# A vision tower's last two turns written as one hand-ordered turn

## The diff under test

The two last turns become one, `tail`. `TAIL` gives PE's order over part 1 (mixer of the last pair), part 2 (experts of the pair before) and the new part 3 (experts of the last pair); ScalarE and VectorE get orders of their own, written out. In the tail the expert products go round the four K/V banks, and the down products of the experts (`md`) into the points bank, in three parts that each follow the hidden blocks they need. The recurrence's steps between DVE and ACT, and the gates, are made by halves of 512 columns. DVE takes the squares of the FFN's hidden values and the bias and ReLU of `mu1.*` of part 2. The choice of experts of part 3 is made by halves, and the last pair is stored by halves.

```diff
-LAST_SCHEDULE = [
...
+TAIL = [
+    (1, ["in0"]), (1, ["cena0"]), (2, ["cenm0"]), (2, ["cenm1"]), (1, ["vara0"]), (2, ["varm0"]), (1, ["in1"]),
+    (2, ["varm1"]), (1, ["cena1"]), (1, ["vara1"]), (2, ["route0", "route1"]), (1, ["k0", "v0", "r0"]),
+    (1, ["k1", "v1", "r1"]), (2, ["one0", "one1"]), (2, ["mu0.0", "mu0.1"]), (2, ["mu0.2", "mu0.3"]),
+    (2, ["md0:0"]), (2, ["mu0.4", "mu0.5"]), (2, ["mu0.6", "mu0.7"]), (2, ["md0:1"]), (2, ["mu1.0", "mu1.1"]),
+    (2, ["md0:2"]), (1, ["wo0", "wo1"]), (1, ["cenf0", "cenf1"]), (2, ["mu1.2", "mu1.3"]), (1, ["varf0", "varf1"]),
+    (2, ["md1:0"]), (1, ["gate0"]), (1, ["up0.0", "up0.1"]), (1, ["up0.2", "up0.3"]), (2, ["mu1.4"]),
+    (1, ["gate1"]), (1, ["dn0"]), (2, ["mu1.5"]), (1, ["up1.0", "up1.1"]), (1, ["up1.2", "up1.3"]),
+    (2, ["md1:1"]), (2, ["mu1.6", "mu1.7"]), (1, ["dn1"]), (3, ["cenm0"]), (2, ["md1:2"]), (3, ["varm0"]),
+    (3, ["cenm1"]), (2, ["out0"]), (3, ["route0"]), (3, ["varm1"]), (2, ["out1"]), (3, ["one0"]),
+    (3, ["mu0.0"]), (3, ["route1"]), (3, ["mu0.1", "mu0.2"]), (3, ["one1"]), (3, ["mu0.3", "mu0.4"]),
+    (3, ["md0:0"]), (3, ["mu0.5", "mu0.6", "mu0.7"]), (3, ["md0:1"]), (3, ["mu1.0", "mu1.1"]), (3, ["md0:2"]),
+    (3, ["mu1.2", "mu1.3"]), (3, ["out0"]), (3, ["mu1.4"]), (3, ["md1:0"]), (3, ["mu1.5", "mu1.6", "mu1.7"]),
+    (3, ["md1:1"]), (3, ["md1:2"]), (3, ["out1"]),
 ]
+MD_CHUNKS = ((0, 1, 2), (3, 4, 5), (6, 7))
+RING_BANKS, MD_BANK = (2, 3, 4, 5), 6
...
+        def bank_at(k):
+
+            return points_ps[:, :] if k == MD_BANK else kv_ps[:, k - 2, :] if k >= 2 else work_ps[:, k, :]
+
+        def groups(it):
+
+            return [range(PIECES // 2), range(PIECES // 2, PIECES)] if is_last(it) else [range(PIECES)]
...
+            def tail(it):
+
+
+                score(it - 1, TILES - 1)
+                attend(it - 1, TILES - 1)
+                mix_input(it, 0)
+                for h in range(2):
+                    moe_input(it, 2, h)
+                for h in range(2):
+                    take_logits(it, 2, h)
+                mix_input(it, 1)
+                choose(it, 2, (0, 1))
+                running_max(it)
+                running_sums(it)
+                mixed_sums(it)
+                mixed_exponent(it)
+                mixed(it)
+                add_mix(it)
+                rectify(it, "mu1.0")
+                rectify(it, "mu1.1")
+                add_moe(it, 2, 0)
+                rectify(it, "mu1.2")
+                rectify(it, "mu1.3")
+                ffn_input(it, 0)
+                ffn_input(it, 1)
+                gate_exponent(it, 0)
+                square_hidden(it, 0)
+                rectify(it, "mu1.4")
+                add_ffn(it, 0)
+                gate_exponent(it, 1)
+                rectify(it, "mu1.5")
+                square_hidden(it, 1)
+                rectify(it, "mu1.6")
+                rectify(it, "mu1.7")
+                add_ffn(it, 1)
+                moe_input(it, 3, 0)
+                add_moe(it, 2, 1)
+                take_logits(it, 3, 0)
+                choose(it, 3, (0,))
+                moe_input(it, 3, 1)
+                take_logits(it, 3, 1)
+                choose(it, 3, (1,))
+                add_moe(it, 3, 0)
+                add_moe(it, 3, 1)
```

More of the change, by code:

```diff
@@ L98, with on_ring, work_uses, tail_uses @@
 QUERIES_AT = (17, 1)
-LAST_SCHEDULE = [
[8 rows of a table removed]
-]
[L110 to L117, removed]
+TAIL = [
[13 rows of a table added]
+]
+MD_CHUNKS = ((0, 1, 2), (3, 4, 5), (6, 7))
+RING_BANKS, MD_BANK = (2, 3, 4, 5), 6
+def on_ring(part, name):
+    return part == 3 or part == 2 and name[0:3] not in ("cen", "var")
 ROUND = float(2 ** 23)
 GELU_CUBE = 0.044715
-def work_uses(schedule, parts):
-    names = [(part, name) for _, part, group in schedule if part in parts for name in group]
+def work_uses(parts):
+    names = [(part, name) for _, part, group in SCHEDULE if part in parts for name in group]
     return {key: n for n, key in enumerate(names)}, len(names)
+def tail_uses():
+    mixer, ring, sums = {}, {}, {}
+    for part, group in TAIL:
+        for use in group:
+            key = (part, use.split(":")[0])
+            if not on_ring(*key):
+                mixer[key] = len(mixer)
+            elif key[1][0:2] == "md":
+                sums.setdefault(key, (MD_BANK, len(sums)))
+            else:
+                ring[key] = (RING_BANKS[len(ring) % 4], len(ring) // 4)
+    return mixer, {**ring, **sums}
 class Signal:
@@ L179, in is_last, with position_of @@
         return isinstance(it, int) and it >= pairs
-    def kind_of(it):
-        return parts_of(it), is_last(it)
+    def position_of(it, key):
+        return tail_position[key] if is_last(it) else position[parts_of(it)][key]
     def uses_before(it):
         if not isinstance(it, int):
-            return (it - first_looped) * per_iteration[all_parts, False] + uses_before(first_looped)
-        return sum(per_iteration[kind_of(x)] for x in range(-1, it))
+            return (it - first_looped) * per_iteration[all_parts] + uses_before(first_looped)
+        return sum(per_iteration[parts_of(x)] for x in range(-1, it))
     def bank_of(it, part, name):
-        n = position[kind_of(it)][(part, name)]
+        if is_last(it) and on_ring(part, name):
+            return ring_banks[(part, name)]
+        n = position_of(it, (part, name))
         if isinstance(it, int):
@@ L312, in vit_kernel @@
         queries_ready = signal("queries_ready", 2)
-        bank_full = [signal(f"bank_full{k}") for k in range(2)]
-        bank_read = [signal(f"bank_read{k}") for k in range(2)]
+        bank_full = [signal(f"bank_full{k}") for k in range(MD_BANK + 1)]
+        bank_read = [signal(f"bank_read{k}") for k in range(MD_BANK + 1)]
         stds_a = signal("stds_a", 2)
@@ L399, in all_iterations @@
                     steps.restart(eng)
-            for it in range(last_looped + 1, pairs + 2):
+            for it in range(last_looped + 1, pairs + 1):
                 turn(it)
@@ L439, in store, with store_half @@
                                      ).then_inc(written.sem, 16)
+            def store_half(it, h):
+                was_read(sp, it, 3, f"out{h}")
+                for b in range(2):
+                    to = out[2 * (it - 1) + b, 1 + h * HALF:1 + (h + 1) * HALF, :].rearrange("(t p) c -> p t c", p=P)
+                    sp.dma_start(to, rm[:, cols(h)].rearrange("p (t b c) -> p t b c", t=TILES // 2, b=2)[:, :, b, :]
+                                 ).then_inc(written.sem, 16)
             def iteration(it):
@@ L632, in part2 @@
                         mm.then_inc(done, 1)
-                    if name == f"out{h}":
-                        bank, done = fill(pe, it, 2, f"out{h}", f"md{h}")
+                    if name.startswith(f"md{h}:"):
+                        chunk = MD_CHUNKS[int(name[-1])]
+                        if chunk[0] == 0:
+                            bank, done = fill(pe, it, part, f"md{h}", f"one{h}")
+                            pe.matmul(bank, w(W_B2), choice_t[:, cols(h)], start=True, stop=False)
+                        bank, done = bank_at(MD_BANK), bank_full[MD_BANK].sem
+                        for k in chunk:
+                            was_read(pe, it, part, f"mu{h}.{k}")
+                            mm = pe.matmul(bank, w(W_MD + k), moe_hidden[:, k, :], start=False,
+                                           stop=(k == 2 * BLOCKS - 1))
+                        if chunk[-1] == 2 * BLOCKS - 1:
+                            mm.then_inc(done, 1)
+                    if f"out{h}" in names:
+                        bank, done = fill(pe, it, part, f"out{h}", f"md{h}")
                         for t in range(4):
@@ L638, in part2 @@
                         mm.then_inc(done, 1)
+            def tail(it):
+                for part, names in TAIL:
+                    if part == 1:
+                        part1(it, names)
+                    else:
+                        if part == 2 and names[0] == "route0":
+                            pe.wait_ge(values_used.sem, values_used.at(it - 1, TILES))
+                            pe.wait_ge(points_copied.sem, points_copied.at(it - 1, PAIR_TILES))
+                        experts(it, part, names)
             def iteration(it):
+                if is_last(it):
+                    tail(it)
+                    return
                 for j in range(SLOTS):
@@ new lines, in gate, with experts @@
+            def gate(it, g):
+                at = spans(it)[g]
+                act.wait_ge(gate_exp_arg.sem, gate_exp_arg.at(it, g + 1))
+                act.activation(rs2[:, at], rs2[:, at], ACT.Exp, scale=-1.0).then_inc(gate_ready.sem, 1)
+            def experts(it, part, names):
+                run, name = run_of(it, part), names[0]
+                _, centre, square, _ = buffers_of(part)
+                for h in range(2):
+                    if f"cenm{h}" in names:
+                        if part == 3:
```

(138 more changed lines are left out.)

320 lines of the change are left out of this document (153 added, 167 removed), and 8 rows, old and new, of the table LAST_SCHEDULE.

## What the kernel has to compute

```python
# per pair of images; 32 images of 128x128 pixels, 64 channels, 1024 sampled tokens per image
q_feat  = bilinear_sample(feature_map, ref)                  # deformable sampling, 8 points per token
off     = gelu(layer_norm(q_feat @ W_o1)) @ W_o2 * 4.0
sampled = bilinear_sample(feature_map, ref + off * scale)
out     = softmax(q . (sampled W_k) / sqrt(dh)) (sampled W_v)
# "mixer": layer norms, k/v/r products, a running WKV recurrence over the tokens, then a gated FFN
x1 = x + (sigmoid(r) * wkv(w, u, k, v)) @ Wo
x2 = x1 + sigmoid(n @ Wr_ffn) * (relu(n @ Wk_ffn) ** 2 @ Wv_ffn)
# "experts": x = x + top-1 routed expert MLP of the normalised x (32 experts, 64 -> 16 -> 64), relu inside
```

## Where the time went without the edit

| what | value |
|---|---|
| median of 3 runs (lowest to highest) | 2797.33 us (2796.76 to 2797.5) |
| profiled execution: time, span | 2797.55 us, 2795.5 us |
| last K/V product ends (timeline) | 2636.5 us |
| PE busy, 2640-2660, 2660-2680, 2680-2700, 2700-2720 | 12.52, 16.16, 16.02, 19.42 us |
| PE busy, 2720-2740, 2740-2760, 2760-2780, 2780-2796 | 16.69, 13.72, 18.79, 9.41 us |
| granted clock in the same eight stretches | 0.97, 0.84, 0.84, 1.00, 1.00, 0.91, 1.00, 0.98 |
| PE's idle ahead of the last turn's two groups of down products (L628) | 0.87, 0.87 us |
| one product of 512 columns (two matmuls with float32 operands) at clock 1.00 | 1.02 us |
| one DVE operation of 128x512 on a PSUM bank | 0.68 to 0.69 us |

### Its profile

How to read it: one execution, slowest core, us unless ns; L and a number is a source line. 1 busy time by engine, 2 the same in 40 slices (tenths; PEclk the granted TensorE clock), 3 DMA queues, 4 the chain that set the end, 5 groups by cost and what they waited for, 6 DMA issues and landing times. The chain is left out here.

```text
span 2795.5 us, 34820 instructions
## 1 busy us (share of the span) xinstructions
PE 2395.1 (86%) x10680; PEld 1563.2 (56%) x10680; DVE 2397.9 (86%) x4013; ACT 1351.6 (48%) x2326; POOL 1975.5 (71%) x2052
## 2 busy tenths in 40 slices
PE   4688888888988888898889889889888988888887
PEld 3465655556555555655556565555546556555533
DVE  5899988999988989998998999889889988888741
ACT  2346454544644454464445446454544645444563
POOL 4777777777777777777777777777777777777400
PEclk8799999999999999999999999999999999999999
DMA  4343333434343343434334343434434344333200
GB/s 160 118 121 119 119 119 103 129 116 127 118 126 118 108 128 111 127 117 126 118 110 131 106 126 117 127 118 117 127 103 126 118 126 119 110 105 103 70 0 15
DMA packets 139228, 314.70 MB, mean 113 GB/s; under 512 B 68912, under 2 KB 69296, under 8 KB 134960
## 3 DMA queue, kind: packets, MB, share of 16 engines
q0 software_dynamic: 98304, 268.57, 33.1%
q1 hardware_dynamic: 40880, 45.58, 5.0%
HBM read 305.62 MB, written 8.40 MB: 112 GB/s over the span
## 5 line engine op out<-in xcount | busy, mean ns | idle before, releaser
L477 POOL DMA_INDIRECT gathered<-pixels,index x2048 | 1975.3, 965 | 649.5 <-issue 615.3
L533 PE MATMUL points_ps<-c_sb,weighed 128*128 128x128 f32 x4096 | 545.5, 291 | 227.4 <-DVE weighed L1069 226.9
L1069 DVE TENSOR_TENSOR weighed<-gathered,tables 128x1024 f32<-128x1024 f32 x512 | 600.9, 1215 | 120.5 <-DMA gathered<-pixels,index 118.9
L533 PEld LDWEIGHTS points_ps<-c_sb,weighed 128*128 128x128 f32 x4096 | 498.5, 151 | 335.3 <-DVE weighed L1069 283.0
L545 PE MATMUL kv_ps<-kv_sb,sampled_t 128*128 128x256 f32 x2048 | 472.4, 384 | 26.5 <-DVE products L1097 26.2
L727 ACT ACTIVATE sampled_t<-points_ps 128x512 f32<-128x512 f32 x256 | 153.2, 598 | 692.9 <-PE points_ps L533 692.8
L545 PEld LDWEIGHTS kv_ps<-kv_sb,sampled_t 128*128 128x128 f32 x2048 | 387.7, 192 | 111.8 <-DVE products L1097 40.5
L623 PE MATMUL work_ps<-nm,w_sb 128*128 128x512 f32 x544 | 289.2, 614 | 36.3 <-DVE xm L1267 35.3
L492 PE MATMUL work_ps<-hn,w_sb 128*128 128x512 f32 x544 | 271.6, 625 | 12.9 <-DVE hn L1123 10.7
L855 ACT ACTIVATE moe_hidden<-work_ps,v_sb 128x512 f32<-128x512 f32 x272 | 186.8, 687 | 161.9 <-PE work_ps L624 161.9
L1104 DVE TENSOR_REDUCE scores<-products 128x128 f32<-128x1024 f32 x128 | 246.9, 1929 | 0.0
(11 more groups left out here) (170 smaller groups left out, 3144.0 us busy)
## 6 DMA issues: line engine op xcount, KB each, us to landing
grid_px<-grid SPq DMA_DIRECT2D x32, 1024.0 KB
gathered<-pixels,index POOLq DMA_INDIRECT x2048
out<-rm SPq DMA_DIRECT2D x32, 256.0 KB
w_sb<-weights SPq DMA_DIRECT2D x1, 1984.0 KB, 9.5
moe_hidden<-consts SPq DMA_DIRECT2D x1, 512.0 KB, 10.4
attended<-cls SPq DMA_DIRECT2D x1, 512.0 KB, 11.9
c_sb<-consts SPq DMA_DIRECT2D x1, 192.0 KB, 5.1
w_sb<-weights SPq DMA_DIRECT2D x1, 192.0 KB, 5.1
```

What stands on the lines that cost most here:

```text
L477: pool.indirect_dma_start(gathered[:, n % RING, k * PATCH:(k + 1) * PATCH], None, pixels, bass.IndirectOffsetOnAxis(ap=index[:, n // TILES ...
L533: mm = pe.matmul(points_ps[:, j * P:(j + 1) * P], weighed[:, n % 2, at:at + 2 * C], ident, is_transpose=True, start=(q == 0), stop=(q == 3))
L1069: ins = dve.tensor_tensor(to[:, :, :, e, :], g[:, :, e, :, :], wt[:, :, e, :].unsqueeze(3).broadcast_to([P, HEADS // 2, 4, C]), ALU.mult)
```

## Measured

Faster: a run takes 0.86% less time than it did.

| | before | after |
|---|---|---|
| median (lowest to highest), 4 runs each | 2797.05 us (2796.61 to 2797.5) | 2772.66 us (2769.65 to 2773.89) |
| ratio to before, 95% interval | 1 | 0.9914 (0.9901 to 0.9926) |
| profiled execution: time, span | 2797.55 us, 2795.5 us | 2769.65 us, 2767.5 us |
| end of the last K/V product | 2636.5 us | 2632.8 us |
| from there to the end of the span | 159.0 us | 134.7 us |

The kernel became 24.4 us faster by the medians. The two profiled executions lie 27.9 us apart, but 3.7 us of that lies ahead of the last K/V product, where nothing was changed: over all eight profiles of this study that product ends between 2632.8 and 2636.5 us.

The account below looks back on a forecast made before the run. PE was taken to set the end, with only its idle (about 33 us) and slow-clock time behind the last sampling removable; gains of 3, 3, 4, 2.5 and 2 us less 1.5 make 13 us: 2784.3 us, range 2777 to 2791.

Parts of the forecast that it names:

- two terms of 3 us: In the tail: the start of the second half's k, v and r products, and the recurrence, about 3 us gained each.
- The recurrence: DVE–ScalarE chain: waits overlap by halves, output product some 7 us earlier; about 4 of PE's 7.4 idle us stay: 3 us.
- The start: Second half's k, v and r products: ahead of the one-hot transposes they wait for less, after half-speed running: about 3 us.
- The clock: Behind PE's gaps in the tail: fewer gaps, less half-clock time, of the roughly 7 us slow rows cost: 2 us.
- The last pair's experts: FFN's down products to 2750.61 us: norm, routing and choice by halves, with leftovers of the pair before between: 4 us.
- Down sums in parts, squares on VectorE: Down products in parts spare two waits of 0.87 us, squares on DVE about 1 us: 2.5 us.
- VectorE's added work: DVE in the tail: sixteen more operations of 0.69 us, 11 us, in strict order; 1.5 us taken back from the gain.
- The feared case: FFN's middle: DVE's queue holds squares and rectifiers, the ring fills, PE stands 3 us more at five places: 2800 us.

## Looking back

### Why the prediction missed the size

The forecast said faster, 2784.3 us with a range of 2777 to 2791, from a sum of 13 us. The kernel took 2772.7 us, 24.4 us less than before: the direction was right and the size was too small, outside the range.

**The main cause.** The kernel became faster above all because its recurrence ends sooner. The mixer's recurrence goes back and forth between VectorE and ScalarE, and TensorE's output product waits for its end. That product started 14.0 us sooner behind the last K/V product (46.9 instead of 61.0 us), where the forecast had two terms of 3 us. Two things moved it. Taking the exchange in two halves of 512 columns is worth 10.1 us by the medians: with that alone undone the kernel took 2782.7 us, and the output product started 7.1 us later. The merged turn with its order and its banks is worth 13.2 us: with halves, down parts and ScalarE's relief all undone it took 2783.95 us against 2797.1 us. Of this, the earlier start of the recurrence brought the output product forward by 6.9 us, as the kernel with only the recurrence made whole shows (54.1 instead of 61.0 us). So 8 of the 11.4 us that the forecast missed lie ahead of the output product.

**The recurrence (3 us foreseen, the step that failed).** The forecast saw correctly that the waits would overlap and the output product could start 7 us sooner. It then took back most of this: it looked at the 7.4 us that TensorE idled in that chain and let 4 of them stay, as if its expert products covered the rest. They don't bound it. TensorE needs 19.0 us for the work of that stretch at full clock, and the stretch was 32.5 us long. So when the output product moves, all behind it moves too. With the recurrence alone made whole again it started 7.1 us later, and TensorE waited 7.80 us for it instead of 1.40. The products directly behind this wait were slow and cost another 1.7 us; 2.0 us more of slow clock came in the last pair's experts, 49 us on.

**The start (3 us foreseen).** Up to the first expert product it is 3.1 us shorter, 25.4 instead of 28.5 us, as foreseen, and as foreseen mostly by the clock: with the gaps of the kernel before filled, 2.4 us of it came too. But the recurrence doesn't begin at that product. Its k, v and r products now stand ahead of the one-hot transposes, and VectorE begins it 24.3 instead of 30.7 us behind the last K/V product, 6.4 us sooner. The forecast named the new place, but priced it only at what these three products would run and wait less. With the gaps of the kernel before filled, VectorE began after 28.2 us, so some 2.5 of the 6.4 us are clock and the rest is the order.

**The clock (2 us foreseen).** Products behind waits were slow before: three products of k, v and r took 5.49 us where 3.03 us are enough. Fourteen useless products in the gaps of the kernel before made it 3.9 us faster, 2793.2 instead of 2797.1. Of these, 2.4 us are the k, v and r products, which the forecast had in the start, and 0.95 us came in the last pair's experts. The slowest sum of all, a group of down products that took 8.73 instead of 7.03 us, gave nothing, because VectorE held the end there. So the term was about right for the kernel before. Eight useless products in the 7.80 us gap of the kernel with a whole recurrence took it from 2782.7 to 2779.2 us, at a granted clock of 1.00 instead of 0.78 (2.4 instead of a mix with 1.2 GHz) behind the gap. In the changed kernel's profiled run, the fastest of four, the granted clock is 1.00 from 2640 to 2760 us. The Trainium skill, "TensorE: Matmul & The Clock Gate", section "HAM oscillation — how this bites in real kernels", describes waits that send the array back to its slow clock so that the work behind them starts cold; both filled kernels agree with that. By how much each gap costs was read from the rows.

**The last pair's experts (4 us foreseen).** From the FFN's last product to the first expert product of the last pair it took 11.8 instead of 15.5 us, 3.7 less, although leftovers of the pair before now stand in it (two down products, 1.7 us, and two groups of transposes, 0.9 us). TensorE had been idle for 7.7 us there, half of the stretch and not most of it as the forecast had it, and 4.0 us are left. That term held. How much of it is the choice by halves and how much the leftovers was not tried apart.

**Down sums in parts, squares on VectorE (2.5 us foreseen).** Too much. With ScalarE's work put back alone the kernel took 2773.7 us, 1.0 us more, which is inside the spread of single runs (2769.65 to 2773.89 us for the changed kernel); down parts and ScalarE's work undone together cost 1.2 us (2783.95 against 2782.73 us, both with a whole recurrence).

**VectorE's added work (1.5 us against).** Nothing to see. VectorE got 16 operations more, but it is busy for 18.45 of 35.4 us in the FFN's stretch, and TensorE has only short waits there, 1.2 us in all (35.40 − 34.18). The feared case, TensorE held in the FFN's middle by VectorE's queue and the kernel at 2800 us, did not arise.

**What stays open.** Four banks instead of two are worth 3.4 us, measured with the halves in place and between medians of four runs that spread over 3.6 and 4.2 us. The rest of the 13.2 us of order and banks was read from the stretches, not taken apart by a run: some 7 us in the earlier recurrence, and the rest behind the output product. Behind the output product the tail is 10.3 us shorter, where the forecast's terms come to about 7. Of this the FFN's stretch gives 4.2 us (35.4 instead of 39.6), of which 1.2 us are less waiting and another part is down products of the pair before that moved out of it; no run took these apart. Nor is it shown why the last pair's experts ran slow in some kernels: they took 37.6 us with a recurrence made whole, but also 37.2 us with only ScalarE's work put back, against 35.6 us in the changed kernel, behind like waits of 1.4 us.

### What to carry to other kernels

Price a chain between engines by when its last result arrives at the engine that sets the end, and not by how much that engine idles meanwhile: here some 7 us of earlier arrival were 7 us, twice. Add to a wait of TensorE what the products behind it lose, but only where they stand on the path (1.7 us of slow down products that VectorE covered were worth nothing), and test that price with useless products in the gap, before moving anything. In a serial tail, cut a chain of two engines in halves first (10.1 us here, where TensorE waited for its end); finer partial sums and a lighter engine that isn't waited for gave about 1 us.

### What the runs showed of the hardware

Adding work made kernels faster, twice: 3.9 us with fourteen products, 3.5 us with eight. The granted clock was 1.00 behind the gaps that they filled, except behind the one ahead of the second half's second expert product, where 2.67 us of idle time stayed and it fell to 0.76.

The clock's fall is not fixed by the gap alone. Ahead of the first expert product of pair 15 TensorE idled 2.15 us in the changed kernel and in the one with a whole recurrence, behind the same instructions. The window behind it, in the changed kernel and in the other:

```profile
2657.50:2664.50 7.00, 6.33 (x17) 2.97 (x18) 5.89 (x12) 6.01 (x11) 0.00 (x0) 1.00 0.00 0
```

```profile
2660.00:2667.00 7.00, 6.22 (x12) 2.60 (x14) 3.99 (x8) 5.30 (x9) 0.00 (x0) 0.76 0.00 0
```

One kept full clock and the other did not, so a price for a gap of this size is a mean. Single runs of the changed kernel spread over 4.2 us (2769.65 to 2773.89); that the clock does this is likely, but only the fastest of them has a trace.

Halving cost almost nothing on ScalarE. An exponential of 1024 columns takes 1.05 us in the kernel with a whole recurrence and the next starts 0.94 us behind it; in the changed one pieces of 512 columns take 0.61 us and start 0.52 us apart, so two pieces cost 0.1 us more than the whole (1.04 against 0.94 us). The Trainium skill, "VectorE: DVE Perf Modes", section "The TRN2 errata — SBUF-src ops pay a fixed extra latency per instruction", gives ScalarE and VectorE a fixed cost per instruction and advises pieces of 512 elements or more; the 0.1 us agree with a cost per instruction, the halves are just that size, and no run here cut this chain finer.
